# All matmuls of a mix in one step of the attention schedule

**Profile.** The page is one execution under the profiler, slowest core; times in us unless marked ns, Lnnn a source line. Parts: engine busy times, 40 slices in busy tenths (PEclk is TensorE's granted clock), DMA queues, the critical chain, the costliest instruction groups (busy, mean ns, idle before and its releaser), DMA issues.

```text
span 616.9 us, 11636 instructions; the slowest of 8 cores (609.6 to 616.9 us)
## 1 busy us (share of the span) xinstructions
PE 549.2 (89%) x4102; PEld 437.0 (71%) x4102; DVE 375.6 (61%) x831; ACT 317.8 (52%) x800; POOL 313.2 (51%) x399
## 2 busy tenths in 40 slices
PE   4899999978888989999999999897898698778997
PEld 2676667865677779877787787565885497547975
DVE  5878885667554455566555555553569658966542
ACT  2699995476242224545535535542367636853221
POOL 5741001901549999886438455022203994114995
PEclk9999999978999999999999999899797899879999
DMA  8371400595045547865776666400048438702450
GB/s 233 119 176 28 125 1 3 141 227 197 1 84 172 171 141 229 266 202 165 198 202 181 189 178 175 132 2 1 18 138 247 147 103 215 230 1 69 141 167 34
DMA packets 38104, 84.00 MB, mean 136 GB/s; under 512 B 4256, under 2 KB 19232, under 8 KB 38048
## 3 DMA queue, kind: packets, MB, share of 16 engines
q1 hardware_dynamic: 38048, 83.28, 47.1%
HBM read 70.15 MB, written 13.11 MB: 135 GB/s over the span
## 4 chain that ended last, share of the span: by engine, by line
PE 61%; POOL 9%; DVE 9%; DMA 9%; issue 6%; ACT 4%; SPq 2%; POOLq 0%; ACTq 0%; DVEq 0%
POOL w_low L818 9%; PE in L419 9%; PE turn L1450 8%; PE in L420 8%; PE in L421 8%; PE mix L1485 8%; PE score L1434 5%; PE score L1422 3%; PE in L1485 3%; DMA w_raw<-in_weights 3%; PE in L1450 2%; SPq L711 2%; DMA q_stack<-scratch_q_l 1%; ACT probs L903 1%; DMA x_even<-in_x 1%
## 5 line engine op out<-in xcount | busy, mean ns | idle before, releaser
L818 POOL TENSOR_TENSOR w_low<-w_raw,w_high 128x256 fp32r<-128x256 f32 x336 | 252.0, 783 | 93.4 <-DVE w_high L1029 89.2
L813 POOL TENSOR_SCALAR w_high<-w_raw 128x1024 fp32r<-128x1024 f32 (+1 forms) x50 | 49.8, 996 | 194.5 <-PE in L421 129.0
L903 ACT ACTIVATE probs<-score,neg_max 128x512 f32<-128x512 f32 x128 | 88.8, 694 | 34.7 <-DVE neg_max L1120 33.5
L1450 PE MATMUL turn<-ident,probs 128*128 128x128 f32 x560 | 89.0, 284 | 9.2 <-ACT probs L903 8.8
L1450 PEld LDWEIGHTS turn<-ident,probs 128*128 128x128 f32 x560 | 71.0, 146 | 23.8 <-ACT probs L903 11.7
L1120 DVE TENSOR_REDUCE neg_max<-score 128x1 f32<-128x512 f32 x128 | 84.3, 681 | 3.1 <-PE score L1434 2.8
L913 ACT ACTIVATE turned<-turn 128x512 f32<-128x512 f32 x105 | 62.4, 594 | 39.1 <-PE turn L1450 39.0
L1485 PE MATMUL mix<-turned,v 128*32 128x128 f32 (+2 forms) x608 | 56.2, 348 | 3.6 <-issue 2.2
L903 ACT ACTIVATE probs<-probs,neg_max 128x256 f32<-128x256 f32 x96 | 47.8, 500 | 20.8 <-DVE neg_max L1132 20.8
L1434 PE MATMUL score<-k_stack,q_stack 128*128 128x512 f32 x128 | 44.8, 434 | 2.6 <-DMA q_stack<-scratch_q_l 2.6
L419 PE MATMUL in<-x_high,w_high 128*128 128x256 f32 (+1 forms) x132 | 38.9, 294 | 2.6 <-DVE x_low L1040 2.3
(11 more groups left out here) (184 smaller groups left out, 1368.3 us busy)
## 6 DMA issues: line engine op xcount, KB each, us to landing
w_raw<-in_weights SPq DMA_DIRECT2D x82, 512.0 KB, 5.3
k_stack<-scratch_k_l SPq DMA_DIRECT2D x14, 512.0 KB, 8.1
scratch_k_l<-chunk_parts SPq DMA_DIRECT2D x8, 512.0 KB, 3.5
scratch_q_l<-chunk_parts SPq DMA_DIRECT2D x8, 512.0 KB, 3.8
q_stack<-scratch_q_l SPq DMA_DIRECT2D x14, 256.0 KB, 7.8
k_stack<-scratch_k_l SPq DMA_DIRECT2D x24, 128.0 KB, 4.8
k_stack<-scratch_k_l3c SPq DMA_DIRECT2D x16, 128.0 KB, 4.0
bias_row<-in_bias_rows SPq DMA_DIRECT2D x5, 256.0 KB, 7.0
```

The source lines that it names most:

```text
L813: nc.gpsimd.tensor_scalar(high, src, 1.0, 1.0, ALU.mult, ALU.mult).then_inc(w_high, 1)
L818: ins = nc.gpsimd.tensor_tensor(low[:, at_part], src[:, at_part], raw(high)[:, at_part], ALU.subtract)
L903: ins = nc.scalar.activation(probs[:, u % PROB_SLOTS, e * st.keys:(e + 1) * st.keys], src[:, e * st.keys:(e + 1) * st.keys], ACT.Exp, scal ...
L1450: ins = nc.tensor.transpose(turn_bank(st, i)[:, a:a + P], probs[:, u % PROB_SLOTS, b:b + P], ident[:, :])
```

**Timings so far.**

| | before |
|---|---|
| median of 3 runs | 630.92 us (618.72 to 633.14) |
| profiled execution | 618.69 us |
| its span on the slowest core | 616.9 us |
| TensorE busy | 549.2 us (89%) |
| VectorE busy | 375.6 us (61%) |
| ScalarE busy | 317.8 us (52%) |
| GpSimd busy | 313.2 us (51%) |
| mix matmuls, all records | 56.2 us, x608 |
| turns | 89.0 us, x560 |

**Task.**

```python
x = _L0_xattn_ref(x, ctx, ...)   # 16 heads of 16, 512 queries x 512 keys
x = _L1_xattn_ref(x, ctx, ...)   # 16 heads of 32, 256 x 256, key mask; then an MLP (gelu, 2048)
x = _L2_xattn_ref(x, ctx, ...)   # 16 heads of 64, 512 x 512, keys and values from x and ctx
x = _L3_xattn_ref(x, ctx, ...)   # self- and cross-attention, 16 heads of 32, 256 x 256, masks; MLP

# the core of each attention:
attn = jnp.einsum('bhdi,bhdj->bhij', q, k) * scale
attn = jax.nn.softmax(attn, axis=-1)
out = jnp.einsum('bhij,bhdj->bhdi', attn, v)
```

**Modification.** All bits of a mix (both parts and all key tiles in l0) are put into one step, 5 steps after the mix's last unit. Before, each part was put there by itself, 5 steps after the part's last unit, with its key tiles spread over three steps (two where there are two key tiles). The numbering of the bits and the instructions that they issue stay as they were.

```diff
-        if u % st.part_units == st.part_units - 1:
-            for j in range(st.key_tiles):
-                put(u, MIX_LAG + min(j, TAKE_LAG - 1), ("mix", st, u // st.part_units * st.key_tiles + j))
+        if u % st.mix_units == st.mix_units - 1:
+            for bit in range(st.per_tile * st.key_tiles):
+                put(u, MIX_LAG, ("mix", st, u // st.mix_units * st.per_tile * st.key_tiles + bit))
```

**Predicted.** TensorE with ScalarE close behind (30.00 and 28.39 of 30 us) bounds the first block, TensorE alone the third. Terms sum to -4.5 us on 618.7, about 614, raised to 617 since two earlier times lie higher; range 607 to 629.

**Effect.** Slower: a run takes 1.8% more time than it did.

| | before | after |
|---|---|---|
| median of 4 runs | 624.82 us (617.14 to 633.14) | 629.49 us (627.29 to 638.71) |
| profiled execution | 618.69 us | 627.29 us |
| span of the slowest core | 616.9 us | 625.5 us |
| median span of cores 0 to 3, and 4 to 7 | 612.4, 612.4 us | 622.1, 621.9 us |
| mean granted clock of the slowest core | 0.964 | 0.966 |

The kernel became slower: ratio 1.0182, 95% interval 1.0151 to 1.0213. The ratio compares fast executions only, without those that are long at a lower granted clock (as the one of 638.71 us, with 0.92 on two cores), and so it is larger than the ratio of the medians. Both dies lost the same, and the slowest core's clock did not fall, so the loss is in the program's own order.

The account below looks back on a forecast made before the run.

Parts of the forecast that it names:

- Each visit to the mix costs TensorE about 0.27 us, beside 0.24 us for 8 records: All blocks: price of switching TensorE to mix matmuls, 0.27 us a visit, besides about 0.24 us for 8 records.
- the forecast's terms for all blocks: TensorE time saved by fewer visits: 9.5 us in the first block, 7.6 in the third, 1.6 in the masked blocks.
- In the first block ScalarE runs dry for most of what is saved, so net 0: First block: 9.5 us of TensorE time saved, ScalarE able to shrink 3.5 us at most and running dry; net 0.
- In the third block the gain stays where projections stand ahead of a mix, and is lost at the four others, -4.4 us: Third block: 5.4 us kept at ten mixes with projections just ahead, about 1 us lost in all at the other four.
- The strongest way to a slower kernel: Bursts starve ScalarE 1 us at each of seven first-block mixes, four uncovered ones stall as much: +11 - 5.4 us, 624 us.

**Why the prediction was wrong.**

The forecast was 617 us, 0.3% below the profiled execution before; the kernel came out 1.8% slower (ratio 1.0182, interval 1.0151 to 1.0213), 627 to 630 us where it had taken about 617 to 619.

The main cause: the change gathers all matmuls of a mix into one burst on TensorE. In the first block VectorE takes its instructions in order, and its copy of the first bank turned after each burst stands ahead of the next row maximum. In the trace a score that ended at 70.97 us got its maximum only from 72.05, ScalarE idled 1.70 us, and TensorE's third score after it waited 0.84 us for the exponential. Eight units took 10.64 us in place of 9.18, the block's scores 83.9 us in place of 75.6. Moving only the choice of units that VectorE copies, with TensorE's order as changed, brought the block to 77.3 us, 6.6 of the 8.3 us; the same move in the kernel before did nothing (75.4 us). With two bursts of half the length for a mix the block took 81.9 us, and with the copy moved as well 72.1. With the first block's mix put back alone, the kernel took 617.44 us against 616.84, a ratio of 1.0005.

The Trainium skill (PSUM — Partial Sum Buffer, section Engine vs sequencer instructions) says that the queues of ScalarE, VectorE and GpSimd are strictly first in, first out. The trace agrees: the finished score lay ready for 1.08 us while VectorE first waited for the bank to copy (the last 0.47 us of an idle time of 2.50) and then copied it (0.61 us).

Point by point:

- *Each visit to the mix costs TensorE about 0.27 us, beside 0.24 us for 8 records.* Right in size. A burst, one visit with 64 records, was to take 2.2 us and took 2.2 (2.85 us from the score ahead of it to the score behind it, less 0.67 for a step without mix), where six visits had taken 3.8 (9.18 less 8 x 0.67). The saving in TensorE's time was real: its busy time fell by 13.5 us (549.2 to 535.7, the slowest core of each), where the forecast's terms for all blocks add up to 18.7.
- *In the first block ScalarE runs dry for most of what is saved, so net 0.* This is the step that failed. It was +8.3 us in the block, and 1.4 us more up to the next one (the median of eight cores, 2.1 on core 2). I had counted the supply of scores and ScalarE's own work, and had not followed what VectorE does between a score and its exponential. (I had also taken the block as 65 us, from 40 to 105; its scores run from 19.8 to 95.2 us of the profiled core. With ScalarE busy 28.39 of 30 us the block could then shrink by 4.1 us at most and not 3.5, which does not change the outcome of this step.) The three units by which scores run ahead of the exponentials were spent not on the burst alone but on burst, turn, copy and maximum in a row. With the copy out of the way, one burst for a mix in place of six visits costs the block 77.3 - 75.6 = 1.7 us.
- *In the third block the gain stays where projections stand ahead of a mix, and is lost at the four others, -4.4 us.* Right in kind within the block: the stretched steps lie where the forecast put them (a wait of 0.72 us for the exponential at three of the four, at 297.37, 342.68 and 387.80 us; at the fourth TensorE waited 3.21 us for a transfer), and the block's scores took 2.6 us less on core 2, 3.4 in the median. The end of the block had no term in the forecast, and part of the gain went there: behind the last burst ScalarE waited 3.24 us for a maximum in place of 1.81, and the mix behind the last score came 1.7 us later or more on every core. With only the blocks behind the first changed, the kernel was not faster (1.0005): of 3.8 us gained in the third block on core 2, 2.7 went in the stretch behind it. The last mix of the block began 3.3 us later there, counted from the last score: 1.7 by this wait, and the rest at a mean granted clock of 0.55 (402.9 to 405.6 us), where the mix ahead of it took 3.09 us in place of 1.95. Here too VectorE's copy stands ahead of the maximum; no run moved it in this block, so its share of the 1.7 us is not shown, and why the clock fell is open.
- *The strongest way to a slower kernel, bursts that starve ScalarE by 1 us at each mix, 624 us.* That is the side on which it ended, and ScalarE did run dry behind each burst. The loss was 1.46 us for a mix (10.64 - 9.18), but not by the burst's length alone: 6.6 of the block's 8.3 us hung on which units VectorE copies.

**What to carry to other kernels.**

Gathering an engine's work into bursts saves its switches, but the engines that it feeds then meet a long gap and a rush behind it; before doing so, follow each in-order queue through the first step after the gap and ask what stands ahead of the instruction that restarts the loop. Here the same bursts cost 6.6 us more or less by which one of every four copies went to VectorE. The last burst of a block needs the same question, as nothing behind it fills the gap: in the third block it took back 1.7 us of the 3.4 gained. And an engine at 100% of a window is not the only limit when another is at 95%: TensorE had 1.6 us less to do for each mix (3.8 to 2.2), and only with half bursts and the moved copy did the first block gain, about 3 us (72.0 to 72.9 on the eight cores, 75.1 to 75.6 before).

**What the runs showed of the hardware.**

Changing between the 128-wide transposes and the 32-wide mix matmuls goes with a price of its own, about 0.27 us a visit: the trace puts 0.17 us of idle weight loading ahead of a visit and 0.20 behind it, with no other engine as releaser. Around the burst of the changed kernel (core 2):

```profile
68.52 1.69 PEld L1485 LDWEIGHTS mix<-turned,v 128*32 128x32 f32 x64 [0.17 <-issue]
70.40 0.14 PEld L1491 LDWEIGHTS mix<-ident,inv_wide 128*128 128x128 f32 x1 [0.20 <-issue]
```

In the burst 64 records take 1.88 us from the start of the first (68.52) to the start of the transpose behind them (70.40), 0.24 us for 8, and such a gap stands only once on each side. The Trainium skill (TensorEngine Tiling (Array Packing), section Key Properties) says that changing the tiling mode, not just the tile, drains TensorE. The idle times on both sides are in line with that; no run here separates such a drain from other costs of the change.
